# Root of the all-nodes stage by Ln and Exp, its transfers in 112 + 13 partitions, eight groups of own rows fetched in the set-up, totals ahead of the way back

**Profiler page.** One profiled execution on the slowest core, in us unless ns is written; L12 is line 12 of the kernel. 1 busy time (PEld: TensorE's weight loads), 2 busy tenths in 40 slices (PEclk: granted clock), 3 DMA queues, 4 the chain that ended last, 5 costly groups with the idle time before them and its releaser, 6 DMA issues. The chain is left out here.

```text
span 2898.1 us, 28580 instructions
## 1 busy us (share of the span) xinstructions
PE 1942.7 (67%) x5928; PEld 955.6 (33%) x5928; DVE 1915.6 (66%) x3542; ACT 913.6 (32%) x1515; POOL 1773.1 (61%) x2188
## 2 busy tenths in 40 slices
PE   2469999995666644355551263777776689888885
PEld 2334444443444422112211131333333233333332
DVE  6857776766888846645557677665565577777763
ACT  0000000000211234435540064333333465565553
POOL 1077777774555546577742134777775777777774
PEclk9879999997777767767775587899888699999997
DMA  2034343442212123211113332122222444444441
GB/s 64 3 103 128 114 133 113 127 124 55 47 46 52 36 74 119 85 25 25 25 20 118 125 120 68 47 58 61 59 57 67 115 122 127 132 129 127 127 131 37
DMA packets 151893, 242.24 MB, mean 84 GB/s; under 512 B 42617, under 2 KB 70500, under 8 KB 150981
## 3 DMA queue, kind: packets, MB, share of 16 engines
q1 hardware_dynamic: 109470, 203.57, 23.1%
q0 software_dynamic: 38400, 37.35, 6.6%
q10 hardware_dynamic: 3958, 0.63, 0.1%
HBM read 183.38 MB, written 66.71 MB: 86 GB/s over the span
## 5 line engine op out<-in xcount | busy, mean ns | idle before, releaser
L1127 POOL DMA_INDIRECT G<-ta,ST x400 | 391.2, 978 | 222.7 <-issue 114.7
L1016 PE MATMUL ps<-big,W0S 128*128 128x512 f32 x800 | 355.4, 598 | 7.5 <-DVE big L1056 7.5
L2205 POOL DMA_INDIRECT XD<-tb,ST x200 | 245.1, 1226 | 76.8 <-issue 59.4
L954 POOL DMA_INDIRECT G<-in_x_dram,ST x200 | 191.5, 958 | 157.8 <-ACT ST L921 98.7
L2216 POOL DMA_INDIRECT out_dram<-XG,SCT x200 | 225.8, 1129 | 97.8 <-issue 53.3
L881 ACT ACTIVATE SQ<-XC 128x512 f32<-128x512 f32 x150 | 94.5, 630 | 542.3 <-DVE XC L876 424.8
L962 POOL DMA_INDIRECT XG<-in_x_dram,ST x200 | 192.5, 962 | 62.8 <-issue 62.5
L1016 PEld LDWEIGHTS ps<-big,W0S 128*128 128x128 f32 x800 | 149.8, 192 | 178.5 <-issue 170.6
L1132 PE MATMUL ps<-ident,H 128*128 128x128 f32 x300 | 60.8, 338 | 204.6 <-DVE H L897 204.6
L1431 POOL TENSOR_TENSOR H<-G,big 128x512 f32<-128x512 f32 x50 | 68.9, 1377 | 151.1 <-ACT G L1503 143.9
L1591 DVE TENSOR_TENSOR_SCAN big<-big,CR,H 64x512 f32<-64x512 bf16 x100 | 151.4, 1514 | 7.2 <-DVE H L1581 1.5
(11 more groups left out here) (449 smaller groups left out, 4898.5 us busy)
## 6 DMA issues: line engine op xcount, KB each, us to landing
ta<-XD SPq DMA_DIRECT2D x50, 256.0 KB, 2.1
Y<-XD SPq DMA_DIRECT2D x50, 256.0 KB, 2.4
W0S<-ew_d SPq DMA_DIRECT2D x25, 512.0 KB
TY<-rcnt_d SPq DMA_DIRECT2D x25, 512.0 KB
ta<-in_x_dram SPq DMA_DIRECT2D x25, 500.0 KB
tb<-in_x_dram SPq DMA_DIRECT2D x25, 500.0 KB
G<-in_x_dram SPq DMA_DIRECT2D x50, 250.0 KB
out_dram<-XG SPq DMA_DIRECT2D x50, 250.0 KB
```

What stands on the lines that cost most here:

```text
L954: nc.gpsimd.indirect_dma_start(G[k][:, c, :], None, x, bass.IndirectOffsetOnAxis(ap=ST[k][:, 0, c:c + 1], axis=0)).then_inc(sem(f"l0 src l ...
L1016: ins = nc.tensor.matmul(PS[2 + 2 * h + m][:], W0S[:, g, 2 * m:2 * m + 2, :].rearrange("p l o -> p (l o)"), MASKED[h][g], start=(g == 0), ...
L1127: nc.gpsimd.indirect_dma_start(G[k][:, c, :], None, table, bass.IndirectOffsetOnAxis(ap=ST[k][:, 0, c:c + 1], axis=0)).then_inc(sem(f"{nam ...
L2205: nc.gpsimd.indirect_dma_start(G3[k][:, c, :], None, tb, bass.IndirectOffsetOnAxis(ap=ST[k][:, 0, c:c + 1], axis=0)).then_inc(sem(f"l3 lan ...
```

**Starting point.**

| What | Value |
| --- | --- |
| time, median of 3 runs | 2900.98 us (2900.2 to 2902.54) |
| profiled execution, and its span | 2899.79 us, 2898.1 us |
| set-up, 40 to 140 us | GpSimd busy 6.36, VectorE 91.18; GpSimd's first fetch of layer 0 follows 97.1 us of idling |
| layer 0, 195 to 660 us (465) | TensorE busy 441.9, GpSimd 345.6, VectorE 336.7; clock granted 1.00 |
| all-nodes stage, 1828 to 2232 us (404, 49 units) | TensorE 302.5, VectorE 242.4, ScalarE 142.2, GpSimd 296.9; clock 0.89 |
| last stage, 2290 to 2898 us (608) | TensorE 505.4, VectorE 414.0, ScalarE 340.0, GpSimd 442.6; clock 0.95 |
| one indirect fetch in layer 0 (line 954) | 958 ns, and about 0.3 us of issue |
| Ln and Exp of a layer norm (lines 890, 892) | 301 and 208 ns |

**Computes.**

```python
h = jnp.maximum(_layernorm(x, axis=-1), 0.0)
x = x + _L0_gnn_ref(h, L0_gnn_weight, src, dst, edge_type_32, L0_gnn_E_per_rel)
...
# layer 0: one 64x64 weight for each of 32 edge types, summed by target
per_node_rel = segment_sum(feat[src], dst * R + etypes, N * R).reshape(N, R, D_in)
out = jnp.einsum('nri,rio->no', per_node_rel, weight)
...
# layer 3, for all nodes: a GRU step on (out, x); out comes from edge aggregates
ir, iz, i_n = jnp.split(out @ Wih + bih, 3, axis=-1)
hr, hz, h_n = jnp.split(x @ Whh + bhh, 3, axis=-1)
r = sigmoid(ir + hr); z = sigmoid(iz + hz); n = tanh(i_n + r * h_n)
return (1.0 - z) * n + z * x
```

**Modification.** Four parts. In the set-up GpSimd also fetches the own rows of groups 1, 3, ... 15, straight into the place where layer 0 adds to them, and layer 0 fetches no own rows for these. In the all-nodes stage the Newton steps on GpSimd become Ln and Exp on ScalarE with a table load ahead of them and one behind, after each tanh; every load and store of 125 partitions becomes two, of 112 and 13. In the last stage ScalarE instead of GpSimd copies the destinations; TensorE turns the rows of the group before back after the total, not ahead of it, and VectorE takes its running sums after the products for the total.

```diff
+        def early_rows(pool, groups):
+            for i in groups:
+                for c in range(8):
+                    nc.gpsimd.indirect_dma_start(XD[:, i * 512 + c * D:i * 512 + (c + 1) * D], None, x,
+                                                 bass.IndirectOffsetOnAxis(ap=LI[:, i, 1, c:c + 1], axis=0)).then_inc(sem("own rows landed"), 16)
+            pool.wait_ge(sem("own rows landed"), 128 * len(groups))
...
+                early_rows(pool, range(1, EARLY, 2))
...
-                        act.wait_ge(sem(f"l0 dst landed {k}"), 128 * r + 128)
+                        if not early(i, k):
+                            act.wait_ge(sem(f"l0 dst landed {k}"), landings(i, r, k))
                         targets(i + 2, k)
...
                 def body(i, r, k):
-                    gather_targets(i, k)
+                    if not early(i, k):
+                        gather_targets(i, k)
                     if exists(i + 3):
                         gather_sources(i + 3, 1 - k)
...
+                    xd = rows(XD[:, bass.ds(i * 512, 512)])
+                    own = xd
+                    if not early(i, k):
+                        dve.wait_ge(sem(f"l0 dst landed {k}"), landings(i, n, k))
+                        own = XG[k][:]
+                    nc.vector.tensor_tensor(xd, rows(PS[7][:]), own, ALU.add).then_inc(sem("l0 x1"), 1)
...
+        PARTS = (slice(0, 112), slice(112, DP))
...
                 def load(i, k):
-                    sp.dma_start(G[k][0:DP].rearrange("p c d -> p (c d)"), x_u[:, bass.ds(i, 1), :].rearrange("p a c -> p (a c)")).then_inc(sem(f"d landed {k}"), 16)
+                    for q in PARTS:
+                        sp.dma_start(G[k][q].rearrange("p c d -> p (c d)"), x_u[q, bass.ds(i, 1), :].rearrange("p a c -> p (a c)")).then_inc(sem(f"d landed {k}"), 16)
...
-                    sp.dma_start(out_u[:, bass.ds(i, 1), :].rearrange("p a c -> p (a c)"), OD[k].rearrange("p c d -> p (c d)")).then_inc(sem(f"d written {k}"), 16)
+                    for q in PARTS:
+                        sp.dma_start(out_u[q, bass.ds(i, 1), :].rearrange("p a c -> p (a c)"), OD[k][q].rearrange("p c d -> p (c d)")).then_inc(sem(f"d written {k}"), 16)
...
-                def newton(i, k):
...
-                    pool.wait_ge(sem("d var"), i + 1)
-                    pool.sem_inc(sem("d pool turn"), 1)
-                    nc.gpsimd.tensor_scalar(v, SM[k][:, 1, :], 1.0 / D, EPS, ALU.mult, ALU.add).then_inc(step, 1)
...
-                    pool.wait_ge(step, count + 1)
-                    for m in range(3):
-                        nc.gpsimd.tensor_tensor(a, y, y, ALU.mult).then_inc(step, 1)
-                        pool.wait_ge(step, count + 4 * m + 2)
-                        nc.gpsimd.tensor_tensor(b, a, v, ALU.mult).then_inc(step, 1)
-                        pool.wait_ge(step, count + 4 * m + 3)
-                        pool.sem_inc(sem("d pool turn"), 1)
-                        nc.gpsimd.tensor_scalar(a, b, -0.5, 1.5, ALU.mult, ALU.add).then_inc(step, 1)
-                        pool.wait_ge(step, count + 4 * m + 4)
-                        nc.gpsimd.tensor_tensor(SM[k][:, 3, :] if m == 2 else y, a, y, ALU.mult).then_inc(sem("d rstd") if m == 2 else step, 1)
-                        if m < 2:
-                            pool.wait_ge(step, count + 4 * m + 5)
-                    pool.sem_inc(step, 1)
...
-                for i in range(3):
+                for i in range(6):
                     biased(i, i // 2, i)
-                newton(0, 0)
-                newton(1, 1)
-                biased(3, 1, 3)
-                biased(4, 2, 4)
-                newton(2, 0)
-                newton(3, 1)
-                biased(5, 2, 5)
 
                 def body(i, n, j):
-                    if unit_exists(i + 4):
-                        newton(i + 4, j % 2)
                     combine(i, j % 2)
                     if unit_exists(i + 6):
                         biased(i + 6, n + 3, (j + 6) % CYCLE)
...
+                load_log_exp(act)
+                for i in range(2):
+                    ln_square(act, i, "d", i)
+                for i in range(2):
+                    ln_rstd(act, i, "d", i)
                 ht(0, 0)
+                ln_square(act, 0, "d", 2)
+                ln_rstd(act, 0, "d", 2)
+                ht(1, 1)
+                ln_square(act, 1, "d", 3)
+                ln_rstd(act, 1, "d", 3)
+                nc.scalar.preload_act_table_set("sigmoid_and_others")
                 gate_r(0, 0)
-                ln_square(act, 0, "d", 2)
-                ht(1, 1)
                 gate_z(0, 0)
-                ln_square(act, 1, "d", 3)
                 ln_square(act, 0, "d", 4)
...
                     nc.scalar.activation(ND[k], PS[7][:, 0:DW], ACT.Tanh, bias=col(C_DIN)).then_inc(sem("d n"), 1)
+                    if unit_exists(i + 4):
+                        load_log_exp(act)
+                        ln_rstd(act, k, "d", i + 4)
+                        nc.scalar.preload_act_table_set("sigmoid_and_others")
...
-                def write_rows(i, n, k):
-                    if not (isinstance(i, int) and i < 2):
-                        pool.wait_ge(sem(f"l3 written {k}"), 128 * n)
-                        pool.sem_inc(sem("l3 out turn"), 1)
-                    nc.gpsimd.tensor_copy(SCT[:, k, :], LI[:, bass.ds(i, 1), 2, :].rearrange("p a c -> p (a c)")).then_inc(sem("l3 dst staged"), 1)
+                def write_rows(i, k):
                     pool.wait_ge(sem("l3 dst staged"), i + 1)
                     pool.wait_ge(sem("l3 rows"), i + 1)
                     pool.sem_inc(sem("l3 out turn"), 1)
...
+                def targets(i, n, k):
+                    if not (isinstance(i, int) and i < 2):
+                        act.wait_ge(sem(f"l3 written {k}"), 128 * n)
+                    nc.scalar.activation(SCT[:, k, :], LI[:, bass.ds(i, 1), 2, :].rearrange("p a c -> p (a c)"), ACT.Copy).then_inc(sem("l3 dst staged"), 1)
...
                     load_log_exp(act)
+                    targets(i, r, k)
...
-                    if began(i - 1):
-                        back(i - 1)
                     for h, c in enumerate(both):
                         pe.wait_ge(sem("l3 scaled"), 2 * i + h + 1)
                         ins = nc.tensor.matmul(PS[3][:], bd[("sumA", "sumB")[h]][:], ZZ[:, c], start=False, stop=(h == 1))
                     ins.then_inc(sem("l3 total"), 1)
+                    if began(i - 1):
+                        back(i - 1)
...
                 def body(i, r, k):
-                    if exists(i + 1):
-                        sums(i + 1)
                     dve.wait_ge(sem("l3 scalers landed"), 32 * i + 32)
                     for h, c in enumerate(both):
                         dve.wait_ge(sem("l3 q"), 2 * i + h + 1)
                         nc.vector.tensor_tensor(ZZ[:, c], PS[6 + h][:], SC[:, c], ALU.mult).then_inc(sem("l3 scaled"), 1)
+                    if exists(i + 1):
+                        sums(i + 1)
```

More of the change, by code:

```diff
@@ L638, in gnn_kernel @@
         BLOCKS = ("w1", "wr", "we", "z", "r", "in", "hz", "hr", "hn")
+        EARLY = 16
+        def early_rows(pool, groups):
[4 more added lines that the diff above has]
+            pool.wait_ge(sem("own rows landed"), 128 * len(groups))
         with nc.Block() as block:
@@ L913, in scan_pair, with early, landings @@
                 dve.wait_ge(sem(name), n + 2 * h + 2)
+        def early(i, k):
+            return k == 1 and (not isinstance(i, int) or i < EARLY)
+        def landings(i, r, k):
+            return 128 * ((i - EARLY) // 2) + 128 if k else 128 * r + 128
         with nc.Block() as block:
@@ L941, in body @@
                         ln_rstd(act, k, "l0", i + 2)
-                        act.wait_ge(sem(f"l0 dst landed {k}"), 128 * r + 128)
+                        if not early(i, k):
+                            act.wait_ge(sem(f"l0 dst landed {k}"), landings(i, r, k))
                         targets(i + 2, k)
-                rounds(act, body)
+                rounds(act, body, tail=6)
             @block.gpsimd
@@ L966, in body @@
                 def body(i, r, k):
-                    gather_targets(i, k)
+                    if not early(i, k):
+                        gather_targets(i, k)
                     if exists(i + 3):
                         gather_sources(i + 3, 1 - k)
-                rounds(pool, body, first=2, peel=2)
+                rounds(pool, body, first=2, peel=2, tail=6)
             @block.sync
@@ L1073, in add @@
                     dve.wait_ge(sem("l0 sums back"), i + 1)
-                    dve.wait_ge(sem(f"l0 dst landed {k}"), 128 * n + 128)
-                    nc.vector.tensor_tensor(rows(XD[:, bass.ds(i * 512, 512)]), rows(PS[7][:]), XG[k][:], ALU.add).then_inc(sem("l0 x1"), 1)
+                    xd = rows(XD[:, bass.ds(i * 512, 512)])
[4 more added lines that the diff above has]
```

(51 more changed lines are left out.)

**Predicted.** It took VectorE without slack to bound the all-nodes stage, TensorE the first layer, GpSimd the last stage: 2901 - 50 (units) - 10 (stage start) - 13 (first layer) - 20 (last stage) = 2808 us, between 2778 and 2850.

**After the run.** Faster: a run takes 4.0% less time than it did.

The change takes the kernel from 2900.59 us (median of 4 runs) to 2785.31 us (2783.7 to 2788.74): a ratio of 0.9604, with a 95% interval of 0.9587 to 0.9621. The forecast was 2808 us, 2778 to 2850.

A forecast was written before the change was run, and what follows sets the result against it.

The forecast's parts named there:

- what would set the pace afterwards: All-nodes stage: ScalarE's loop from tanh to tanh would take 6.85 us a unit, about 7.25 with hand-overs.
- The strongest way to the other side: All-nodes stage: stores land no earlier, 3.07 us adds to each unit, 154 us more, about 3020 us; slower: chance 0.04.
- what the stage waited for before: All-nodes stage: VectorE has no slack, working 242.4 us and waiting 137.0 us for stores issued behind GpSimd's Newton steps.
- the split: All-nodes stage: cutting stores into 112 + 13 partitions removes one cause of the 137.0 us wait; not sized separately.
- the all-nodes term: All-nodes stage: a unit goes from 8.24 to about 7.25 us, so 1.0 us x 50 = 50 us go.
- The stage's start: Start of the all-nodes stage: about 10 us of Newton steps and first load go.
- the bound on layer 0: First layer: TensorE is busy 441.9 of 465 us, so relieving GpSimd gives at most 23 us; counted 13.
- free fetches in the set-up: Set-up: 64 early fetches need about 83 of some 95 us in which GpSimd idles, so should cost nothing.
- the last stage: Last stage: GpSimd sets the pace; moving destination copy and wait to ScalarE gives up to 30 us, counted 20.

**Why the prediction was right, and where it was wrong.**

The main cause is the root of the all-nodes stage leaving GpSimd. The kernel's time fell from 2900.59 to 2785.31 us. With the Newton steps put back on GpSimd and everything else left as changed, it took 2860.32 us: some 74 of the 115 us were gone again (ratios to the kernel before of 0.9858 and 0.9604), and a unit of the stage took 8.60 us instead of 7.05 (8.69 before). In that run GpSimd's Newton steps (5.5 us), combining sum (1.24 us) and sum with the bias (1.7 us) follow each other without a gap and make up the unit, so GpSimd sets the pace. Not all of this is its own work: some 1.7 us of the 8.6 are times in which it and VectorE hold each other up (an estimate from one unit of the trace), and these went together with the Newton steps, so no run tells the two apart.

Point by point:

- **Right: what would set the pace afterwards.** The prediction added up ScalarE's loop of tanh, table load, Ln, Exp, table load, copy, sigmoid, and the reset and finishing matmul that close it: 6.85 us, about 7.25 with hand-overs. The trace after shows that chain at 7.05 us, unit after unit. The strongest way to the other side, the 3.07 us of loads, Ln and Exp added to every unit in full, did not happen: without these pieces the loop comes to 3.78 us of a unit of 8.69, so it had that much slack. A switch of the table costs here what the load's record shows, 1.28 us: the load starts 0.01 us after tanh ends, and Ln 0.02 us after the load. The page "ScalarE: Activation LUTs" of the Trainium skill (section "What ACT_TABLE_LOAD costs") gives 1283 ns for the load, as measured here, and a drain of 1380 ns beside it, which this trace does not show.
- **Wrong: what the stage waited for before.** The prediction said that VectorE had no slack because it waited 137.0 us for output stores to land, and counted the Newton steps only as what held the stores back. With the split transfers and the Newton steps together this wait fell to 28.1 us, and the unit went from 8.69 to 8.60 us only: VectorE now waited 66.5 us for GpSimd. So the wait for stores was mostly a place where the lateness of a full engine showed, not its source: SyncE issues each store behind a load that waits for GpSimd's sum with the bias, and before the change it waited for that sum for 312.2 of the 404 us. GpSimd's busy share of 73% (296.9 of 404 us) hid how full it was, since the gaps between dependent small Newton steps do not count as busy; over the whole stage it waited for VectorE's variances for only 21.4 us.
- **Right in kind, not sized: the split.** Transfers land sooner in 112 + 13 partitions: with the root on ScalarE and loads and stores whole the kernel took 2803.72 us, some 17 us more by the ratios (0.9662 against 0.9604), with 79.9 us of waits for stores. Whole transfers ran on 3 tenths of the DMA engines at about 126 GB/s, split ones on 7 to 8 tenths at about 250. The page "DMA: Bandwidth & Descriptors" of the Trainium skill (section "Why a DMA increments its semaphore by 16 and not by 1") says that a transfer uses the largest number of engines up to 16 that divides the slowest dimension of both its sides, so 5 for 125 partitions and 16 for 112. The trace agrees for 125 partitions, as 5 of 16 is 0.31; the split ones show twice the rate, and no more than 8 tenths of the engines in a slice. The split is worth about 17 us once GpSimd is free and, by the stage's length with the Newton steps (399.0 against 404.0 us), 5 us while it is not.
- **Too small: the all-nodes term.** Forecast 50 us for the units, measured 70.5. The prediction divided 404 us by 49 and got 8.24 us a unit; but the last units, beside which no new ones are started, are short (the last five steps from one output to the next are 5.73 to 2.83 us), and those in the middle of the stage took 8.69. Against 7.05, that is 1.64 us for each, not 1.0. The stage's start gave 7 us, forecast 10.
- **Wrong: the bound on layer 0.** The prediction said that TensorE is busy 441.9 of 465 us, so that at most 23 us can be gained, and counted 13. The layer became 29.0 us shorter, 18.5 instead of 20.1 us a group, and without the early fetches (2807.33 us in all) it went back to 20.1 us. Busy time was no bound: a matmul's record lasts 592 ns, but the next one starts before it ends, so a matmul that starts up to 0.16 us late leaves no idle time in the profile. In the layer before the change ten of them take 4.45 us, one every 0.43 us, as this row of its timeline shows:

```profile
399.77 4.45 PE L1016 MATMUL ps<-big,W0S 128*128 128x512 f32 x10
```

  The kernel before showed the shorter group as well: its first sums into the own rows lay 18.4 to 18.7 us apart, before GpSimd's fetches (busy time and issue fill 456 of the 465 us) slowed the rest to 20.1.

- **Wrong: free fetches in the set-up.** The 64 early fetches were to cost nothing in GpSimd's idle time. The set-up became 6.5 us longer, and 6.6 us shorter again without them. VectorE sets the pace there (busy 93.05 us between 40 and 140 us): its last one-hot comparison starts at 125.3 us with the fetches, and at 118.5 without. Beside the fetches the comparisons themselves come later: between 46 and 118 us they start at most 0.20 us apart without them (but for one pause of 0.31 us), while with them about one in four starts 0.21 to 0.26 us behind the one ahead of it. GpSimd's time was idle, but using it slowed VectorE.
- **Wrong: the last stage.** The prediction took 30 us of GpSimd's copying and waiting as up to 30 us of time and counted 20; 9.2 came. With the copy put back on GpSimd and the new order kept, the kernel took 2788.46 us, which cannot be told from the full change, and the stage 647.4 us, against 657.9 before. So the order of the totals gave what the stage gave, and the copy nothing: without the copy's pause one scatter takes 1230 instead of 1111 ns, and what sets GpSimd's pace there is not shown.

That the total came within 23 us is partly luck, because the misses cancel in part: two terms were too small (by 20 and 16 us), and three too large (by 11 us in the last stage, 6.5 us in the set-up and 3 us in the start of the all-nodes stage).

**What to carry to other kernels.**

Where one engine waits for a transfer, ask what issued the transfer late, and whether an engine in that chain has any gap at all: small dependent steps can fill an engine whose busy share is only 73%. A pace is read from the distance between like instructions in mid-stage, not from busy time (records overlap) and not from the mean of a stage with short ends. Work taken off an engine that feeds indirect transfers is not yet time gained: look at whether its remaining instructions grow into the space.

**What the runs showed of the hardware that was not expected.**

- A scatter's instruction on GpSimd took 1129 ns before, 1230 ns with the copy ahead of the scatters gone, and 1111 ns with it put back, while the stage took 648.7 us without the copy and 647.4 with it. The medians are 973, 1002 and 973 ns, so most of the difference lies in the long ones (up to 3.07 us).
- VectorE's norm multiply and GpSimd's sums hold each other up when they meet: with the Newton steps on GpSimd they took 1369 and 1538 ns on average between 1900 and 2100 us, without them 681 and 1265 ns, transfers split in both. The one that begins first keeps its time: the multiply took 1.77 us when the combining sum was 0.01 us ahead of it, and 0.69 us when it began first, and then the sum took 1.69 to 1.78 us in place of 1.24.
- TensorE's granted clock in the all-nodes stage rose from 0.89 to 1.00: before, some stretches ran at the lower of its two levels, 1.2 GHz, and after, all at 2.4 GHz. Its busy share went from 75% (302.5 of 404 us) to 79% (262.9 of 333.5). No run changed the clock alone, so what it gave is not known.
